# Contracting 192 features as 128 + 64 rows instead of 96 + 96, with the 64-row rests of neighbouring items on the two halves of TensorE's array

**Profiler page.** One profiled execution on the slowest core, in us unless ns is written; L12 is line 12 of the kernel. 1 busy time (PEld: TensorE's weight loads), 2 busy tenths in 40 slices (PEclk: granted clock), 3 DMA queues, 4 the chain that ended last, 5 costly groups with the idle time before them and its releaser, 6 DMA issues.

```text
span 133.1 us, 3418 instructions
## 1 busy us (share of the span) xinstructions
PE 123.9 (93%) x1183; PEld 79.8 (60%) x1183; DVE 66.8 (50%) x263; ACT 63.8 (48%) x204; POOL 39.5 (30%) x99
## 2 busy tenths in 40 slices
PE   6999999999998897999799889999969999999992
PEld 2354765466665653666455545776455679886881
DVE  2699319656459476486718634666530233510041
ACT  2112322784559867366916963954277210314400
POOL 6313073000029426063806841837050000300000
DMA  3999991000786968841000000000000000010011
GB/s 103 243 279 232 360 272 39 0 5 0 205 231 185 202 170 228 226 119 49 0 0 7 0 0 5 2 0 0 5 0 0 5 0 0 0 34 30 0 32 44
DMA packets 8192, 11.03 MB, mean 83 GB/s; under 512 B 1408, under 2 KB 6752, under 8 KB 8176
## 3 DMA queue, kind: packets, MB, share of 16 engines
q1 hardware_dynamic: 7552, 10.11, 28.0%
q10 hardware_dynamic: 336, 0.34, 1.2%
q0 software_dynamic: 288, 0.36, 1.1%
HBM read 5.06 MB, written 0.44 MB: 41 GB/s over the span
## 4 chain that ended last, share of the span: by engine, by line
PE 82%; DVE 5%; ACT 5%; POOL 3%; issue 3%; ACTq 0%
PE psum L857 10%; PE psum L969 9%; PE psum L996 9%; PE psum L871 9%; PE psum L794 7%; PE psum L1006 6%; PE psum L980 6%; PE psum L936 5%; PE psum L920 5%; PE psum L907 3%; DVE att L705 3%; ACT att L520 3%; PE psum L962 2%; POOL att L500 2%; PE psum L849 2%
## 5 line engine op out<-in xcount | busy, mean ns | idle before, releaser
L520 ACT ACTIVATE att<-att,nmax 128x288 f32<-128x288 f32 x36 | 18.9, 525 | 8.9 <-DVE nmax L705 8.9
L705 DVE CUSTOM_DVE_ANT_0 att<-psum,att 128x288 f32<-128x288 f32 x36 | 15.7, 446 | 5.2 <-PE psum L929 3.3
L497 POOL TENSOR_SCALAR textw<-att,rsum 128x32 f32<-128x32 f32 x32 | 9.3, 290 | 27.6 <-DVE rsum L643 27.6
L500 POOL TENSOR_SCALAR att<-att,rsum 128x256 f32<-128x256 f32 (+1 forms) x36 | 17.2, 480 | 1.0 <-DVE rsum L643 1.0
L936 PE MATMUL psum<-idf,att 128*128 128x128 f32 x72 | 13.5, 285 | 2.2 <-ACT attT L354 1.0
L936 PEld LDWEIGHTS psum<-idf,att 128*128 128x128 f32 x72 | 8.0, 141 | 9.5 <-issue 4.8
L996 PE MATMUL psum<-xnT,w_s 96*128 96x256 f32 (+1 forms) x48 | 12.5, 409 | 0.2 <-ACT xnT L529 0.2
L871 PE MATMUL psum<-wv_s,xnT 96*128 96x384 f32 (+2 forms) x32 | 12.6, 524 | 0.0
L969 PE MATMUL psum<-attT,v 128*32 128x288 f32 x192 | 12.5, 408 | 0.0
L475 POOL TENSOR_TENSOR rstd<-vareps,neghalf 128x1 f32<-128x1 f32 (+2 forms) x6 | 4.4, 726 | 26.3 <-DVE vareps L614 26.3
L794 PE MATMUL psum<-warm 128*128 128x512 bf16 x29 | 9.8, 478 | 1.2 <-DVE act_dummy L587 1.2
(11 more groups left out here) (112 smaller groups left out, 198.8 us busy)
## 6 DMA issues: line engine op xcount, KB each, us to landing
att<-tpos SPq DMA_DIRECT2D x32, 144.0 KB, 2.7
w_s<-in_w SPq DMA_DIRECT2D x2, 576.0 KB, 12.8
wv_s<-in_wv SPq DMA_DIRECT2D x1, 576.0 KB, 7.7
wo_s<-in_wout SPq DMA_DIRECT2D x1, 576.0 KB, 10.8
attT<-in_bucket_mask SPq DMA_DIRECT2D x1, 447.5 KB, 10.7
wqT_s<-in_wqT SPq DMA_DIRECT2D x1, 386.0 KB, 8.5
wq_s<-in_wq SPq DMA_DIRECT2D x1, 384.0 KB, 9.5
wk_s<-in_wk SPq DMA_DIRECT2D x1, 384.0 KB, 10.0
```

The costliest lines, as they stand in the source:

```text
L500: nc.gpsimd.tensor_scalar(e, e, rsum[:, g:g + 1], 1.0, ALU.mult, ALU.mult).then_inc(weights_done, 1)
L520: nc.scalar.activation(e, e, ACT.Exp, bias=nmax[:, g:g + 1], scale=-1.0, accum_out=esum[:, g:g + 1]).then_inc(exp_done, 1)
L705: last = nc.vector.tensor_tensor_reduce(e, bank[:, 0:N], e, -1.0, BIG, ALU.add, ALU.min, nmax[:, g:g + 1])
```

**Timings so far.**

| | before |
|---|---|
| span | 133.1 us |
| TensorE matmuls (PE) | 123.9 us, 93% |
| TensorE weight loads (PEld, overlap PE) | 79.8 us, 60% |
| VectorE (DVE) | 66.8 us, 50% |
| ScalarE (ACT) | 63.8 us, 48% |
| GpSimd (POOL) | 39.5 us, 30% |
| TensorE's granted clock | 1.00 in every stretch |
| chain of work that ended last | PE 82%, DVE 5%, ACT 5%, POOL 3%, issue 3% |
| `q`, `k` (L857) / `v` (L871) / `f1` (L996) in that chain | 10% / 9% / 9% |

**Reference program.**

```python
def reference(x, txt, tok_w, tok_b, Wq, Wk, Wv, Wout, bout, Wpos, rel_content_bias, rel_pos_bias,
              in_weight, in_bias, out_weight):
    h = tok_ref(x, tok_w, tok_b)                 # fake-quantised 8x8 patches @ tok_w + tok_b: (2, 256, 192)
    h = jnp.concatenate([h, txt], axis=1)        # (2, 288, 192)
    h = h + attn_ref(_layernorm(h), ...)
    h = h + ffn_ref(_layernorm(h), ...)
    return h

def attn_ref(x, ...):                            # H=8, DK=64, DV=96, F=96
    q = (x @ Wq).reshape(b, n, H, DK).transpose(0, 2, 1, 3)
    k = (x @ Wk).reshape(b, n, H, DK).transpose(0, 2, 1, 3)
    v = (x @ Wv).reshape(b, n, H, DV).transpose(0, 2, 1, 3)
    q = q / jnp.float32(DK) ** 0.5
    content_logits = jnp.einsum('bhid,bhjd->bhij', q + rel_content_bias, k)
    pos = central_mask_embed(n, F)               # (2n-1, 96) of 0 and 1
    pos_k = (pos @ Wpos).reshape(2 * n - 1, H, DK).transpose(1, 0, 2)
    pos_logits = relative_shift(jnp.einsum('bhid,hjd->bhij', q + rel_pos_bias, pos_k))
    attn = jax.nn.softmax(content_logits + pos_logits, axis=-1)
    out = jnp.einsum('bhij,bhjd->bhid', attn, v).transpose(0, 2, 1, 3).reshape(b, n, H * DV)
    return out @ Wout + bout

def ffn_ref(x, in_weight, in_bias, out_weight):
    h = jax.nn.gelu(jnp.einsum('td,hd->th', xt, in_weight) + in_bias, approximate=False)   # 768 hidden
    return jnp.einsum('th,ho->to', h, out_weight)
```

**Modification.** The 192 features are split as 128 + 64 rows. Each `q`, `k`, `v` and `f1` item is now one matmul over all 128 rows and a rest over 64 rows. In `xn` the last 64 features stand twice (DVE writes them a second time), so that after the transpose both halves of the array's rows hold them; items alternate between the halves, and the rests of up to four neighbouring items are issued first, ahead of the 128-row matmuls. The list of items is regrouped so that such neighbours exist. The position weights are computed transposed, with weights and data swapped (`waT`, copied by ACT), and turned by three transposes (`wa`); their bias is kept in a tile `biasb`, which DVE adds in place of the row of ones. The last 64 rows of Wv are loaded twice. Not shown below: the layouts of the inputs on the host, the wider gpos, and `ta` and `vt`, which run over 128 and 64 rows.

```diff
--- before.py
+++ after.py
@@ -75,36 +75,37 @@
     for n in (3, 4):
         add("tok", n, eng="V")
     add("xnT", 2, eng="A")
+    add("waT", eng="A")
+    add("v", 2, 0, eng="A")
     add("wa", eng="A")
-    add("v", 2, 0, eng="A")
     for n in (1, 2):
         add("v", n, VH - 1, eng="V")
     add("ta", eng="V")
     for n in (3, 4):
         add("xnT", n, eng="A")
-    add("q", 0, 0, eng="A")
+    for p in (0, 1):
+        add("q", 0, p, eng="A")
+        add("k", 0, p, eng="V")
     for n in (3, 4):
         add("v", n, VH - 1, eng="V")
-        add("aT", n - 3, eng="A")
-    add("q", 0, 1, eng="A")
+    add("aT", 0, eng="A")
+    add("aT", 1, eng="A")
     add("aT", 2, eng="V")
-    fill = [("k", 0, 0), ("k", 0, 1)]
-    fill += [(kind, 0, p) for p in range(2, PAIRS) for kind in "qk"]
+    fill = {BURST: [(kind, 0, p) for p in (2, 3) for kind in "qk"]}
     order = band_order(CHUNKS)
     for n, c in enumerate(order):
-        if n % BURST == 0:
-            for it in fill[0:2]:
-                add(*it)
-            fill = fill[2:]
+        for it in fill.get(n, []):
+            add(*it)
         add("T", 0, c)
     def bands(a, z):
         return [("T", 1, c) for c in order[a:z]]
-    filler = {0: [("aT", 3), ("aT", 4), ("q", 1, 0), ("k", 1, 0)], 1: bands(0, 4),
-              2: bands(4, 8) + [("q", 1, 1)], 3: [("k", 1, 1)] + bands(8, 10), 4: bands(10, 14), 5: bands(14, 18),
-              6: [("v", 3, 0)], 7: [("v", 4, 0)], 8: [("q", 1, 2)], 10: [("k", 1, 2)], 12: [("q", 1, 3)],
-              14: [("k", 1, 3)]}
+    def both(p, z):
+        return [(kind, 1, p) for p in range(p, z) for kind in "qk"]
+
+    filler = {0: [("aT", 3), ("aT", 4)] + bands(0, 4), 1: both(0, 2), 2: bands(4, 8), 3: bands(8, 10), 4: bands(10, 14), 5: bands(14, 18),
+              6: [("v", 3, 0), ("v", 4, 0)], 10: both(2, 4)}
     G = B * per
...
@@ -146,8 +147,36 @@
     return items
-def early_fusion_kernel(nc, xpat, txt, wpat, tok_b, wq, wqT, wk, wv, wout, bout, wpos, cols, w1, w2,
-                        ident, bucket_mask, out):
+def rests_shared(items):
+
+
+    runs, first = {}, 0
+    while first < len(items):
+        kind = items[first][0]
+        last = first + 1
+        if kind in ("q", "k", "v", "f1"):
+            while (last < len(items) and last - first < 4
+                   and (items[last][0] == kind if kind in ("v", "f1") else items[last][0] in ("q", "k"))
+                   and lower_half(items[last]) != lower_half(items[last - 1])):
+                last += 1
+            runs[first] = last
+        first = last
+    return runs
+
+
+def lower_half(item):
+
+
+    kind, key, _ = item
+    if kind == "v":
+        return (key[0] - 1) % 2
+    if kind == "f1":
+        return key[1] % 2
+    return int(kind == "k")
+
+
+def early_fusion_kernel(nc, xpat, txt, wpat, tok_b, wq, wqT, wk, wqk, wv, wv_tail, wout, bout, wpos, cols, w1,
+                        w1_tail, w2, ident, bucket_mask, out):
     KP, KT, BP = xpat.shape
     B, NT, D = txt.shape
...
@@ -213,28 +243,31 @@
...
         wqT_s = sb("wqT_s", [128, PAIRS, D + 1])
-        wv_s = sb("wv_s", [KP + 1, KT, HDV + H * NB])
+        wv_s = sb("wv_s", [TP, 2, HDV + H * NB])
+        biasb = sb("biasb", [TP, H * NB])
         wo_s = sb("wo_s", [128, OC, D])
-        w1_s = sb("w1_s", [KP, KT, HID * 128])
+        w1_s = sb("w1_s", [TP, HID * 128])
+        w1t_s = sb("w1t_s", [TP, HID // 2, 128])
         w2_s = sb("w2_s", [128, HID, D])
         posw = sb("posw", [F, HDK + NB])
...
+        xn = sb("xn", [TP, NTILES, 2 * TP])
         upper = sb("upper", [B * NT, D])
         stats = sb("stats", [TP, NTILES, 6])
         meanvar = sb("meanvar", [TP, NTILES, 2])
         vareps = sb("vareps", [TP, NTILES])
...
         rstd = sb("rstd", [TP, NTILES])
-        xnT1 = sb("xnT1", [KP + 1, KT, B * N])
-        xnT = xnT1[0:KP, :, :]
+        xnT = sb("xnT", [TP, 2, B * N])
         qc = sb("qc", [128, PAIRS, B * N])
         kc = sb("kc", [128, PAIRS, B * N])
...
@@ -424,9 +457,12 @@
...
-            sp.dma_start(wv_s[0:KP, :, 0:HDV], wv).then_inc(ld["wv"], 16)
+            sp.dma_start(wv_s[:, 0, 0:HDV], wv).then_inc(ld["wv"], 16)
+            sp.dma_start(wv_s[0:REST, 1, 0:HDV], wv_tail).then_inc(ld["wvt0"], 16)
             sp.dma_start(wqT_s[:], wqT).then_inc(ld["wqT"], 16)
+            sp.dma_start(wv_s[REST:TP, 1, 0:HDV], wv_tail).then_inc(ld["wvt1"], 16)
             sp.dma_start(wq_s[:], wq).then_inc(ld["wq"], 16)
+            sp.dma_start(wqk_s[:], wqk).then_inc(ld["wqk"], 16)
             sp.dma_start(colv[:], cols).then_inc(ld["cols"], 16)
             sp.dma_start(wk_s[:], wk).then_inc(ld["wk"], 16)
             sp.dma_start(maskf, bucket_mask[:, 0:REL + TREL]).then_inc(ld["mask"], 16)
...
@@ -459,9 +496,6 @@
...
-            nc.gpsimd.memset(xnT1[BIAS:BIAS + 1, 0, :], 1.0)
-            nc.gpsimd.memset(wv_s[BIAS:BIAS + 1, 0, 0:HDV], 0.0).then_inc(zeroed, 1)
-            wait_zeroed(pool, "bias")
             nc.gpsimd.memset(h[B * NT:TP, 0, :], 0.0).then_inc(zeroed, 1)
...
@@ -544,9 +578,15 @@
                     last = nc.scalar.copy(gpos[64:128, :, NB:2 * NB], g2[64:128])
                 elif kind == "wa":
-                    src = bank[:, 0:KT * H * NB].rearrange("p (k f) -> p k f", k=KT)
-                    nc.scalar.activation(wv_s[0:KP, :, HDV:], src[0:KP], ACT.Copy, scale=DK ** -0.5)
-                    last = nc.scalar.copy(wv_s[BIAS:BIAS + 1, 0, HDV:], src[BIAS:BIAS + 1, 0, :])
+                    src = bank[:, 0:3 * TP].rearrange("p (k a f) -> p k a f", k=3, a=PAIRS)[:, :, :, 0:2 * NB]
+                    for k in range(2):
+                        nc.scalar.copy(wv_s[:, k, HDV:].rearrange("p (a f) -> p a f", a=PAIRS), src[:, k])
+                    last = nc.scalar.copy(biasb[:].rearrange("p (a f) -> p a f", a=PAIRS), src[:, 2])
+                elif kind == "waT":
+
+                    nc.scalar.activation(waT_s[:, 0:D], bank[:, 0:D], ACT.Copy, scale=DK ** -0.5)
+                    nc.scalar.activation(waT_s[:, D:2 * TP], bank[:, TP:D], ACT.Copy, scale=DK ** -0.5)
+                    last = nc.scalar.copy(waT_s[:, 2 * TP:], bank[:, D:D + 1])
                 elif kind == "k":
                     b, p = key
                     cs = slice(b * N, b * N + N)
...
@@ -617,7 +657,9 @@
                 dve.wait_ge(rstd_ready, nth + 1)
                 for n in group:
-                    nc.vector.tensor_scalar(xn[:, n, :], h[:, n, :], meanvar[:, n, 0:1], rstd[:, n:n + 1],
+                    nc.vector.tensor_scalar(xn[:, n, 0:D], h[:, n, :], meanvar[:, n, 0:1], rstd[:, n:n + 1],
+                                            ALU.subtract, ALU.mult)
+                    nc.vector.tensor_scalar(xn[:, n, D:], h[:, n, TP:D], meanvar[:, n, 0:1], rstd[:, n:n + 1],
                                             ALU.subtract, ALU.mult).then_inc(xn_ready, 1)
             pieces = [(wf, w_low, w8, 1)]
...
@@ -677,14 +719,12 @@
...
-                    src = bank[0:rows, c0:c0 + H * NB].rearrange("p (h f) -> p h f", f=NB)
                     part = a3[0:rows, n]
                     rest = arow[0:rows, n]
-                    nc.vector.tensor_copy(part[:, :, 0:NB], src).then_inc(a_step, 1)
                     if kind == "v":
                         empty_v(nc.vector.tensor_copy, dve, *key, bank)
-                    dve.wait_ge(a_step, 3 * a_order.index(n) + 1)
-                    last = nc.vector.tensor_tensor(rest, src, part[:, :, 0:NB], ALU.subtract)
+                    last = nc.vector.tensor_tensor(rest, bank[0:rows, c0:c0 + H * NB].rearrange("p (h f) -> p h f", f=NB),
+                                                   biasb[0:rows].rearrange("p (h f) -> p h f", f=NB), ALU.add)
                 elif kind == "v":
                     last = empty_v(nc.vector.tensor_copy, dve, *key, bank)
                 elif kind == "aT":
...
@@ -764,8 +804,12 @@
...
+                    dve.wait_ge(a_step, 4 * a_order.index(n) + 1)
+                    nc.vector.tensor_tensor(rest, rest, part[:, :, 0:NB], ALU.subtract).then_inc(a_step, 1)
+                    dve.wait_ge(a_step, 4 * a_order.index(n) + 2)
                     nc.vector.tensor_copy(part[:, :, NB:2 * NB], rest).then_inc(a_step, 1)
-                    dve.wait_ge(a_step, 3 * a_order.index(n) + 2)
+                    dve.wait_ge(a_step, 4 * a_order.index(n) + 3)
                     nc.vector.tensor_tensor(part[:, :, 2 * NB:3 * NB], rest, part[:, :, NB:2 * NB],
...
@@ -793,6 +837,51 @@
...
+
+            def f1_columns(group):
+                return (0, NP) if group == 0 else (NP, N + NT)
+
+            def rest_of(i):
+
+                kind, key, _ = items[i]
+                bank = psum[:, i % 8, :]
+                half = lower_half(items[i])
+                rows = slice(half * REST, (half + 1) * REST)
+                if kind == "v":
+                    n, columns = key
+                    pe.wait_ge(ld["wv"], 16)
+                    pe.wait_ge(ld[f"wvt{half}"], 16)
```

(155 more changed lines are left out.)

6 lines of the change are left out of this document (3 added, 3 removed).

**Predicted.** TensorE was taken as the bound, busy for 93% of the span; 8.9 us less work, minus 5.9 us of new waits and hidden saving, left 3.0 us saved: 132.2 us, range 129.0 to 134.8.

**After the run.** Slower: a run takes 7.0% more time than it did.

The changed kernel takes 144.97 us (median of 143.97 to 146.66) against 135.19 us: 9.8 us slower, a ratio of 1.070 (95% interval 1.064 to 1.076). The profiled execution took 146.66 us, with a span of 144.8 us. The executions of the changed kernel differ in their mean granted clock: 0.953 in the profiled one and 0.964, 0.976 and 0.964 in the others.

A forecast was written before the change was run, and what follows sets the result against it.

The forecast's parts named there:

- Its way to the other side: Whole kernel: rests don't overlap as the scores do, saving some 4 us, waits stand, 137 us; chance of slower 0.13.
- The saving on TensorE: Matmuls of q, k, v and f1: TensorE was to lose 8.9 us of work in all.
- if the rests overlap in the same way, an item costs 0.83 us: q and k items: 0.54 us plus a rest of 0.29, as in the score matmuls, 0.83 us instead of 1.07.
- q and k give 3.1 us instead of 3.9: Forecast for q and k: sixteen items save 3.9 us.
- v gives 0.4 us instead of 2.2: Forecast for v: a 1.73 us item saves about 0.4, six of eight find a partner, 2.2 us.
- f1 gives 1.1 us instead of 2.8: Forecast for f1: the last six items, 6.46 us before, save 1.5 us and the six before them 1.3.
- The waits: 5.9 us forecast: TensorE's lost cover: three new waits plus saving hidden in the attention stage take back 5.9 us.
- 2.2 us before the first band: First bands: ACT needs 1.75 + 1.57 us to empty aT 0 and 1, against about 1.5 of transposes; 2.2 us wait.
- 1 us for the position weights: At v 1: TensorE waits 1 us for ACT's copies of the position weights.
- About 2.1 us more in front of the second sequence's bands: Second sequence's bands: 2.1 us of q and k move behind them, adding about 2.1 us to a 1.20 us wait.
- The forecast of a little hidden saving: Attention stage: parts of the chain run over DVE and POOL, so about 0.6 us of the saving is hidden.

**Why the prediction was wrong.**

The prediction was 132.2 us (129.0 to 134.8), faster with a chance of 0.83; the time is 145.0 us. Its way to the other side was that the rests would not overlap and that the saving would shrink to some 4 us, for 137 us. The saving did shrink to 4.6 us, but the rests overlapped: that number was met for another reason. Three terms of the sum failed: the saving was 4.3 us smaller, the waits that cost time 4.5 us larger, and the low clock, 3.5 us, was not in it. Together that is 12.3 of the 12.8 us by which the forecast was off.

**The main cause** is where the regrouped list puts the q and k items. It leaves nothing in front of the bands, so TensorE stands idle while ACT and DVE empty `aT`: 8.3 us there instead of 1.2, with half clock behind both waits. Putting two runs of four back there, and nothing else, took the changed kernel from 145.0 to 139.6 us. The list does the same without the split: with nothing changed but the list the kernel before goes from 136.0 to 148.2 us, and from 135.9 to 142.4 when warm-up matmuls keep the clock up.

What the split is worth depends on the list. With the new list it gains: 148.2 us without it and 145.0 with it, or 142.4 and 141.4 with warm-up matmuls in both. With the old list, where ten of the sixteen q and k rests and six of the eight v rests have no partner, it loses: 140.7 us in its one execution at full clock, against 135.9. So the two parts do not add up, and no list tried with the split beats the kernel before, the one with the two runs put back included.

**The saving on TensorE: 8.9 us forecast, 4.6 measured** (the matmuls of q, k, v and f1 take 40.8 us before and 36.2 in the changed kernel at full clock). The step "if the rests overlap in the same way, an item costs 0.83 us" was right for q and k: a run of four takes 3.4 us, 0.85 an item. The term was still mis-sized:
- q and k give 3.1 us instead of 3.9. The price of an item before, 1.07 us, was too high for some: three of the four items between the scores had cost 0.97 us and the fourth 1.17, 4.1 us in all, and the four take 3.3 now.
- v gives 0.4 us instead of 2.2. The forecast took 1.73 us for an item of 456 columns, the dearest one; the item just ahead of it in the same chain had taken 1.53. Two v items have no partner, and each takes 0.84 us for the rest and 0.84 for the 128-row matmul, 1.68 us instead of 1.49: a rest alone costs more than what it replaces.
- f1 gives 1.1 us instead of 2.8. The last six items went from 6.46 to 5.64 us, 0.8 less where 1.5 was forecast. Two rests take 0.74 us, four take 1.28, and the 128-row matmuls behind them take 0.59 us each, where an item of two 96-row matmuls took 1.08, or 0.54 for each.

**The waits: 5.9 us forecast, 10.4 measured.** "2.2 us before the first band" came out as 2.4, and "1 us for the position weights" as 0.7. The first was right in its mechanism: ACT was done with these `aT` at 35.2 us, and DVE with the third one 0.1 us later. "About 2.1 us more in front of the second sequence's bands" was the step that failed: 4.7 us more. The 2.1 us of q and k that had stood there are gone, as forecast; the other 2.6 us are a delay that the forecast put at nothing. ACT empties these `aT` only behind the exponentials of the first four scores, and the scores were late: the new list puts twelve bands in one piece ahead of them, the last two of the first eight among these, and DVE then waited 2.9 us for the bands to land. The kernel before shows no such wait. Not foreseen at all were 1.8 us for the norm of tiles 3 and 4. DVE writes them behind its work on v 1, which it starts at 21.93 us instead of 20.07 and which has one more step (`biasb`), and then it writes the last 64 features a second time (0.31 and 0.58 us for the two tiles). The last 0.8 us are waits for POOL in the attention stage, where 0.6 was forecast.

**The low clock: not in the forecast, 3.5 us.** The kernel before had shown a clock of 1.00 in every stretch, and I took it as given. Behind the waits of 2.4 and 5.9 us the changed kernel runs at a granted clock of 0.50 (1.2 GHz instead of 2.4) for about 6 us each time, where a run of four q and k items takes 5.5 to 5.8 us instead of 3.4. With matmuls of zeros in the waits the clock stays at 1.00 and the time falls from 145.0 to 141.4 us. This is the mechanism that the Trainium skill describes (TensorE: Matmul & The Clock Gate, "What's actually happening"): the default state is throttled, and activity releases it. The trace agrees in the two levels and in what stands ahead of the fall. One run does not fit the release: with the split and the old list TensorE was busy in all of the 20.1 us from 27.8 to 47.9 us, and the clock stayed at 0.50.

**Where the gain behind the bands went.** From the first v of the attention stage to the first f1 the changed kernel takes 47.1 us instead of 47.5, though TensorE has 0.9 us less to do; the rest became waits for POOL's scaling (1.5 us instead of 0.7 in the whole kernel). From f1 to the end it takes 33.2 instead of 33.7 us. The forecast of a little hidden saving there was of the right kind.

**What stays open.** Whether the split pays once the bands have cover, the first eight bands are sent ahead of any run of four and the clock stays up was not tried. That the late bands lengthened the second wait by 2.6 us is read from the timelines and was not tested by a run of its own. Nor is it shown which share of the 4.9 us of the split with the old list belongs to rests without a partner. An estimate from its rows at full clock: a q or k item alone takes 1.36 us, where an item took 1.06 on average before, so ten of them cost 3.0 us more, and three pairs, at 1.85 us instead of 2.14, give 0.9 back.

**What to carry to other kernels.**

Grouping like work to share an engine's array can take it out of the places where it covered somebody else's latency. Before counting the saving, ask of every item that moves which wait it stood in front of, and follow the new wait through the engines that work in order (here DMA, DVE, ACT, TensorE). A full clock in one profile is not given: a change that opens gaps can lose it, so price the work behind each new gap at both levels. Price a group of overlapped rests from rows with as many of them in a row; a rest without a partner costs as much as the full matmul behind it (0.68 and 0.68 us, 0.84 and 0.84 us here).

**What the runs showed of the hardware.**

- The clock can stay low under full load. In the split with the old list TensorE was busy for 20.1 of 20.1 us at a clock of 0.50, behind waits of only 0.70, 1.16 and 0.37 us; the changed kernel had nearly the same three waits (0.70, 1.15 and 0.38 us) and went on at 1.00 for 7.5 us.
- The clock varies between executions of one program: 0.89 to 0.976 in the split with the old list (157.4 to 144.6 us). The kernel before, too, ran at 0.975 or 0.987 in 5 of its 14 executions beside these runs.
- Four 64-row rests of 288 columns in a row, on alternating halves of the array, took 0.29 to 0.36 us each, against 0.54 us for each of the 128-row matmuls behind them; a single one took 0.68 us, with a 128-row matmul behind it.
- The 144 KB transfer of one band for which DVE waited took 3.9 us from issue to landing in the kernel after, with 149 GB/s moving meanwhile; in the kernel before such transfers took 2.0 to 4.5 us, 2.7 in the median.
